# Low-rank products of a mixture-of-experts stage in two fp32r parts, two blocks at once in the row halves of the array

**Trace summary.** The page is one execution under the profiler, slowest core; times in us unless marked ns, Lnnn a source line. Parts: engine busy times, 40 slices in busy tenths (PEclk is TensorE's granted clock), DMA queues, the critical chain, the costliest instruction groups (busy, mean ns, idle before and its releaser), DMA issues.

```text
span 148.5 us, 2161 instructions; the slowest of 8 cores (146.6 to 148.5 us)
## 1 busy us (share of the span) xinstructions
PE 132.9 (89%) x754; PEld 71.7 (48%) x757; DVE 99.5 (67%) x230; ACT 71.9 (48%) x103; POOL 61.2 (41%) x98
## 2 busy tenths in 40 slices
PE   6599999999897999999899989999979999999910
PEld 2134675886443333332233222324738974699900
DVE  2004676796887998686777757195471857999881
ACT  4017504343427767758776778781236015763020
POOL 6899930650635401153842420000057000999230
PEclk9959999999999999999999999999999999999985
DMA  3999400399951222970000000000000000000003
GB/s 107 209 281 338 103 0 0 103 125 121 123 66 55 99 80 46 309 247 2 0 4 0 0 0 0 4 0 0 0 0 4 2 0 0 0 4 0 0 0 141
DMA packets 8008, 9.55 MB, mean 64 GB/s; under 512 B 2045, under 2 KB 5885, under 8 KB 7998
## 3 DMA queue, kind: packets, MB, share of 16 engines
q1 hardware_dynamic: 7566, 9.09, 25.9%
q10 hardware_dynamic: 432, 0.33, 0.9%
HBM read 5.94 MB, written 0.52 MB: 44 GB/s over the span
## 4 chain that ended last, share of the span: by engine, by line
PE 73%; ACT 9%; DVE 7%; DMA 4%; issue 2%; POOL 1%; POOLq 1%; ACTq 0%; DVEq 0%
PE ps L1222 11%; PE ps L1346 8%; PE ps L1210 8%; PE ps L1368 7%; PE ps L1183 6%; ACT QS L579 5%; PE ps L1033 5%; DMA w_dq<-in_attn_Wdq 4%; PE ps L1027 3%; PE ps L1041 2%; PE ps L1103 2%; PE ps L1062 2%; PE ps L1193 2%; DVE nm L824 2%; ACT prob L661 2%
## 5 line engine op out<-in xcount | busy, mean ns | idle before, releaser
L824 DVE TENSOR_REDUCE nm<-ps 128x1 f32<-128x512 f32 x64 | 40.7, 686 | 10.3 <-PE ps L1183 10.3
L661 ACT ACTIVATE prob<-ps 128x1024 f32<-128x1024 f32 x32 | 31.9, 1023 | 9.2 <-PE ps L1210 9.0
L1183 PE MATMUL ps<-KS,QS 96*128 96x512 bf16 x64 | 22.4, 381 | 0.7 <-ACT QS L579 0.6
L1210 PE MATMUL ps<-QS,KS 99*128 99x512 bf16 x64 | 18.9, 381 | 1.5 <-ACT QS L579 1.0
L1222 PE MATMUL ps<-prob,V 128*32 128x512 f32 x128 | 16.8, 604 | 1.1 <-ACT O L579 1.1
L557 POOL TENSOR_TENSOR hid_part<-prob,hid_part 128x512 fp32r<-128x512 f32 x7 | 11.9, 1737 | 11.5 <-ACT hid_part L579 11.5
L460 POOL TENSOR_TENSOR rstd<-vareps,half 128x2 f32<-128x2 f32 x4 | 2.8, 695 | 27.4 <-DVE vareps L731 27.4
L1183 PEld LDWEIGHTS ps<-KS,QS 96*128 96x128 bf16 x64 | 6.2, 96 | 16.1 <-DVE nm L824 10.5
L579 ACT ACTIVATE QS<-ps 3x1024 bf16<-3x1024 bf16 (+1 forms) x11 | 9.5, 862 | 7.9 <-PE ps L1193 5.2
L1048 PE MATMUL ps<-warm 128*128 128x512 bf16 x38 | 12.0, 422 | 1.4 <-DVE warm L718 1.2
L1368 PE MATMUL ps<-w_out_part,hid_part 128*128 128x256 f32 x96 | 12.5, 289 | 0.0
(11 more groups left out here) (189 smaller groups left out, 214.1 us busy)
## 6 DMA issues: line engine op xcount, KB each, us to landing
KS<-k_part SPq DMA_DIRECT2D x12, 128.0 KB, 5.6
QS<-q_part SPq DMA_DIRECT2D x18, 64.0 KB, 2.6
w_i<-in_ffn_WiT SPq DMA_DIRECT2D x1, 1024.0 KB, 7.0
w_out<-in_ffn_WoT SPq DMA_DIRECT2D x1, 1024.0 KB, 9.3
xT<-in_xT SPq DMA_DIRECT2D x2, 256.0 KB, 4.6
ctxT<-in_ctxT SPq DMA_DIRECT2D x1, 512.0 KB, 7.5
x<-in_x SPq DMA_DIRECT2D x1, 512.0 KB, 10.6
out<-x SPq DMA_DIRECT2D x2, 256.0 KB, 2.1
```

Source lines behind the costliest of these rows:

```text
L661: nc.scalar.activation(prob[:, u % PROBS, 2 * i:2 * i + 2, :], ps[:, SC[p % 2]:SC[p % 2] + 2, :], ACT.Exp, scale=SCALE).then_inc(exp_done, 1)
L824: nc.vector.reduce_max(nm[:, g % 2, t, j:j + 1], ps[:, RING_BANK["max", n], :], AX_X, negate=True)\
L1183: nc.tensor.matmul(ps[:, bank, :], QS[0:ROWS, slot(g, j), chunk(t)], KS[0:ROWS, slot(g, j), :], start=True, stop=True).then_inc(mx_done, 1)
L1210: last = nc.tensor.matmul(ps[:, SC[p % 2] + a, :], KS[0:MROWS, head, chunk(kt)], QS[0:MROWS, head, :], start=True, stop=True)
```

**Old kernel.**

| what | us |
|---|---|
| time, median of 3 runs (range) | 151.72 (150.69 to 151.82) |
| the profiled execution's own time | 150.24 |
| its span on the slowest core | 148.5 |
| TensorE busy in the span | 132.9 (89%) |
| VectorE busy | 99.5 (67%) |
| ScalarE busy | 71.9 (48%) |
| GpSimd busy | 61.2 (41%) |

**Task.**

```python
logits = jnp.einsum('bsd,ed->bse', x, Wg) + bg
scores = jax.nn.softmax(logits, axis=-1)
topv, topi = jax.lax.top_k(scores, TOP_K)
w = jnp.sum(jax.nn.one_hot(topi, E, dtype=x.dtype) * topv[..., None], axis=-2)
base = jnp.einsum('bsd,fd->bsf', x, Wi)
lora_low = jnp.einsum('bsd,erd->bser', x, A)
lora = jnp.einsum('bser,efr->bsef', lora_low, B)
h = jax.nn.relu(base[:, :, None, :] + lora)
expert_out = jnp.einsum('bsef,df->bsed', h, Wo)
out = jnp.einsum('bse,bsed->bsd', w, expert_out)
```

**Patch.** The low-rank factors are kept in two fp32r parts (three products of 16 rows, 48 rows in all) and no longer in three bf16 parts (six products, 96 rows). The 48 rows are stored twice, at partitions 0 and 64, and `up_first` and `up_second` now take a pair of blocks, one in each half of the array's rows. `up_second` waits for the relu of both blocks of its pair. The loop over f on TensorE is written out in a new order. VectorE writes the scaled branch back to its PSUM bank, not to SBUF, so a bank is free for `up` only when the sum in `hid` is made. The high part of block 7 is made by ScalarE, not by VectorE. GpSimd makes two parts of `loraB` where it made three, and an fp32r copy of the identity, against which `stack` is transposed by matmuls.

```diff
-        stack = sb("stack", [P, 2, NT, 100], BF16)
-        lowS = sb("lowS", [P, T], BF16)
-        dlS = sb("dlS", [P, T], BF16)
+        stack = sb("stack", [P, 2, NT, P], F32R)
+        lowS = sb("lowS", [P, T], F32R)
+        dlS = sb("dlS", [P, T], F32R)
         hid_part = [sb(f"hid_part{i}", [P, HID, T], F32R) for i in range(2)]
...
+        LORA_PART = (0, 0, 1)
+        LORA_ROWS = len(LORA_PART) * ER
+        LORA_SIDE = (0, P // 2)
...
-            for t, w in enumerate(K_PART):
-                sp.dma_start(lora_k[t * DH:(t + 1) * DH, :], loraB_part[w][:, :]).then_inc(lora_in, 16)
+            for side in LORA_SIDE:
+                for t, w in enumerate(LORA_PART):
+                    sp.dma_start(lora_k[side + t * ER:side + (t + 1) * ER, :].bitcast(F32),
+                                 loraB_part[w][:, :].bitcast(F32)).then_inc(lora_in, 16)
...
-            copy(lowS[0:MROWS, :], ps[0:MROWS, 6, 0:T // 2].bitcast(BF16)).then_inc(low_ready, 1)
...
             hid_high(FC - 2)
+            hid_high(FC - 1)
...
-            then(nc.vector.tensor_copy(terms[:, :, 0:3, :], spread(full, 3)))
-            nc.vector.tensor_tensor(rho[:, :], rho[:, :], rhos[:, :, 0], ALU.subtract)
-            then(nc.vector.tensor_tensor(full, full, terms[:, :, 0, :], ALU.subtract))
-            nc.vector.tensor_copy(rhos[:, :, 1], rho[:, :])
-            then(nc.vector.tensor_copy(terms[:, :, 3:5, :], spread(full, 2)))
-            nc.vector.tensor_tensor(rhos[:, :, 2], rho[:, :], rhos[:, :, 1], ALU.subtract)
-            nc.vector.tensor_tensor(terms[:, :, 5, :], full, terms[:, :, 3, :], ALU.subtract).then_inc(stack_ready, 1)
+            then(nc.vector.tensor_copy(terms[:, :, :, 0, :], spread(full, 4)))
+            nc.vector.tensor_tensor(rhos[:, :, 1], rho[:, :], rhos[:, :, 0].bitcast(F32), ALU.subtract)
+            for side in range(2):
+                last = nc.vector.tensor_tensor(terms[:, :, 2 * side, 1, :], full, terms[:, :, 0, 0, :].bitcast(F32),
+                                               ALU.subtract)
+            last.then_inc(stack_ready, 1)
...
-            nc.vector.tensor_copy(dlS[0:ROWS, :], ps[0:ROWS, 7, 0:T // 2].bitcast(BF16)).then_inc(dl_ready, 1)
...
             for f in range(FC):
                 dve.wait_ge(z2_done, f + 1)
-                nc.vector.scalar_tensor_tensor(t2[:, f % 2, :], ps[:, f % Z, :], 0.0, rho_b, ALU.max, ALU.mult)\
-                    .then_inc(t2_ready, 1)
+                z = ps[:, f % Z, :]
+                nc.vector.scalar_tensor_tensor(z, z, 0.0, rho_b, ALU.max, ALU.mult).then_inc(t2_ready, 1)
                 dve.wait_ge(t2_ready, f + 1)
-                nc.vector.tensor_tensor(hid[:, f, :], hid[:, f, :], t2[:, f % 2, :], ALU.add).then_inc(h_ready, 1)
+                nc.vector.tensor_tensor(hid[:, f, :], z, hid[:, f, :], ALU.add).then_inc(h_ready, 1)
 
             last = FC - 1
-            dve.wait_ge(h_ready, FC)
-            dve.wait_ge(down_done, last - HID + 1)
-            nc.vector.tensor_copy(hid_part[0][:, last % HID, :], hid[:, last, :]).then_inc(last_hi, 1)
-            dve.wait_ge(last_hi, 1)
+            dve.wait_ge(hid_hi, FC)
             nc.vector.tensor_tensor(hid_part[1][:, last % HID, :], hid[:, last, :],
                                     hid_part[0][:, last % HID, :].bitcast(F32), ALU.subtract).then_inc(last_lo, 1)
...
...
             def up(f, halves=(0, 1), parts=(0, 1, 2)):
 
                 if f >= Z:
-                    pe.wait_ge(t2_ready, f - Z + 1)
+                    pe.wait_ge(h_ready, f - Z + 1)
                 ts = slice(halves[0] * T // 2, (halves[-1] + 1) * T // 2)
                 for n in parts:
                     a, w = PARTS[n]
...
                                          x2T_part[a][:, c, ts], start=(n == 0 and c == 0 and halves[0] == 0), stop=False,
                                          skip_group_check=True)
 
-            def up_first(f):
-
-                nc.tensor.matmul(ps[:, f % Z, :], lora_k[0:ROWS, chunk(f)], lowS[0:ROWS, :], start=False, stop=True,
-                                 skip_group_check=True).then_inc(z1_done, 1)
-
-            def up_second(f):
-
-                pe.wait_ge(h1_ready, f + 1)
-                nc.tensor.matmul(ps[:, f % Z, :], lora_k[0:ROWS, chunk(f)], dlS[0:ROWS, :], start=False, stop=True,
-                                 skip_group_check=True).then_inc(z2_done, 1)
+            def up_first(m):
+
+                for f, side in zip((2 * m, 2 * m + 1), LORA_SIDE):
+                    rows = slice(side, side + LORA_ROWS)
+                    nc.tensor.matmul(ps[:, f % Z, :], lora_k[rows, chunk(f)], lowS[rows, :], start=False, stop=True,
+                                     skip_group_check=True).then_inc(z1_done, 1)
+
+            def up_second(m):
+
+                pe.wait_ge(h1_ready, 2 * m + 2)
+                for f, side in zip((2 * m, 2 * m + 1), LORA_SIDE):
+                    rows = slice(side, side + LORA_ROWS)
+                    nc.tensor.matmul(ps[:, f % Z, :], lora_k[rows, chunk(f)], dlS[rows, :], start=False, stop=True,
+                                     skip_group_check=True).then_inc(z2_done, 1)
 
             def down(f, js=range(NT)):
                 for n, (a, w) in enumerate(PARTS):
                     if n == 0:
-                        pe.wait_ge(*((hid_hi, f + 1) if f < FC - 1 else (last_hi, 1)))
+                        pe.wait_ge(hid_hi, f + 1)
                     if n == 2:
                         pe.wait_ge(*((hid_lo, f + 1) if f < FC - 1 else (last_lo, 1)))
                     for j in js:
...
             up(4)
             up(5)
             pe.wait_ge(stack_ready, 1)
-            for k, (bank, rows, done) in enumerate(((6, MROWS, low_done), (7, ROWS, dl_done))):
+            rows = P // 2 + LORA_ROWS
+            for k, (bank, done) in enumerate(((6, low_done), (7, dl_done))):
                 for j in range(NT):
-                    last = nc.tensor.transpose(ps[0:rows, bank, 0:T // 2].bitcast(BF16)[:, chunk(j)],
-                                               stack[:, k, j, 0:rows], identb[:, :])
+                    last = nc.tensor.matmul(ps[0:rows, bank, chunk(j)], stack[:, k, j, 0:rows], identr[:, :], start=True,
+                                            stop=True)
                 last.then_inc(done, 1)
             pe.wait_ge(low_ready, 1)
-            pe.wait_ge(lora_in, 16 * NTERM)
+            pe.wait_ge(lora_in, 16 * 2 * len(LORA_PART))
             up_first(0)
-            nc.tensor.matmul(ps[:, 6, :], selrho[0:MROWS, :], lowS[0:MROWS, :], start=True, stop=True)\
+            nc.tensor.matmul(ps[:, 6, :], selrho[0:LORA_ROWS + 2, :], lowS[0:LORA_ROWS + 2, :], start=True, stop=True)\
                 .then_inc(rho_done, 1)
             up_first(1)
             pe.wait_ge(dl_ready, 1)
-            for f in range(FC):
-                if f + 2 < FC:
-                    up_first(f + 2)
-                up_second(f)
-                if Z <= f + 4 < FC:
-                    up(f + 4)
-                if f >= DOWN_LAG:
-                    down(f - DOWN_LAG)
+            up_second(0)
+            up_first(2)
+            up_second(1)
+            up(6)
+            up(7)
+            up_first(3)
+            up_second(2)
+            down(0)
+            down(1)
+            up_second(3)
+            down(2)
+            down(3)
             for f in range(FC - DOWN_LAG, FC - 2):
                 down(f)
             for js in ((0, 1), (2, 3)):
```

More of the change, by code:

```diff
@@ L111, in decoder_layer @@
         blockmask = sb("blockmask", [P, P])
-        selrho = sb("selrho", [P, P], BF16)
+        identr = sb("identr", [P, P], F32R)
+        selrho = sb("selrho", [P, P], F32R)
         half = sb("half", [P, NT])
@@ L125, in decoder_layer @@
         loraB = sb("loraB", [P, ER * F // P])
-        loraB_part = [sb(f"loraB_part{i}", [P, ER * F // P], BF16) for i in range(NSPLIT)]
-        lora_k = sb("lora_k", [P, F], BF16)
+        loraB_part = [sb(f"loraB_part{i}", [P, ER * F // P], F32R) for i in range(2)]
+        lora_k = sb("lora_k", [P, F], F32R)
         att = sb("att", [P, NT, D])
@@ L203, in decoder_layer @@
         sel = sb("sel", [P, 2, NT, ER])
-        stack = sb("stack", [P, 2, NT, 100], BF16)
-        lowS = sb("lowS", [P, T], BF16)
-        dlS = sb("dlS", [P, T], BF16)
+        stack = sb("stack", [P, 2, NT, P], F32R)
+        lowS = sb("lowS", [P, T], F32R)
+        dlS = sb("dlS", [P, T], F32R)
         hid_part = [sb(f"hid_part{i}", [P, HID, T], F32R) for i in range(2)]
-        x2T, t2 = attT, O
+        x2T = attT
         rho_b = att[:, 0:T // D, :].rearrange("p j n -> p (j n)")
@@ L286, in decoder_layer @@
         t2_ready, h_ready, y_done = sem("t2_ready"), sem("h_ready"), sem("y_done")
-        last_hi, last_lo = sem("last_hi"), sem("last_lo")
+        last_lo = sem("last_lo")
         res_3 = sem("res_3")
@@ L344, in decoder_layer @@
         VALUE_BANK = (OB,) * (NG - 1) + (MB,)
```

(33 more changed lines are left out.)

**Forecast.** TensorE was taken to bound this stretch, almost without a gap up to 140.02 us. 1.8 us saved against 4 us of new waits gave 2 us net slower: 153.7 us, range 151.8 to 155.6.

**Effect.** Run time went up by 4.0%.

The kernel takes 157.31 us (median, 156.41 to 157.89) against 151.20 us before (150.69 to 151.82), 4 runs each: a ratio of 1.0397, 95% interval 1.0324 to 1.0469. It is 6.1 us slower. Now and then an execution of any kernel is some per cent longer, with a lower clock on a whole die; the ratios leave such executions out.

What follows compares the result with a forecast made beforehand.

Steps and rivals of the forecast that it cites:

- The first wait: At the second up_second: relu 3 stands behind block 0's high part on ScalarE, so TensorE idles 2.3 us from about 124.9.
- The second wait: Near 132.2 us: block 3's high part waits for down(0), relus 6 and 7 follow, and TensorE idles another 1 us.
- 4 us of new waits: On TensorE: total claimed for waits added because up_second needs both relus of its pair, set against 1.8 us saved.
- The base products (up) of the last two blocks: The two remaining ups, behind the second up_second: played with the durations of the kernel before, with no fall in clock.
- If the two of a pair run together in the array's halves, half of that, 1.8 us, leaves TensorE: 16 low-rank matmuls of 0.22 us each on TensorE: running a pair's two together saves half their time, 1.8 us.
- The strongest way to the other side: Relus come early enough, not held by high parts; only halved matmuls and shorter VectorE blocks count: 1.7 us faster, 150.0 us.
- VectorE's add from PSUM called off the path: VectorE's sum for hid, reading the branch from PSUM: cheaper, but claimed to lie off the path that sets the time.

**Why the prediction was wrong.**

It forecast 2 us slower, 153.7 us, with 151.8 to 155.6 as its range; measured were 157.31 us, 6.1 us slower. The direction was right; the size was a third, and the time lies outside the range.

The main cause of the outcome: TensorE's new order makes each second low-rank product wait for the relus of two blocks; the array stands for 2.5 us in mid-stage, and during that wait its clock falls to half. Put alone into the kernel before, that order made it 3.5% slower (156.41 us; interval 2.7 to 4.3%), nearly all of the 4.0% of the whole change. The remaining part of the change gives none of this back, since a pair of half-row products between full-row ones saved nothing.

- **The first wait, forecast as 2.3 us of an idle TensorE: right.** 2.48 us were measured. It was put down to ScalarE, which makes the high part of block 0 (the first fp32r part of `hid`), and waits for VectorE's sum for it, before the relu of block 3. With the high parts two places further back in ScalarE's queue the wait was 0.15 us and the kernel took 153.3 us.
- **The second wait, forecast as 1 us: right.** It was 1.25 us, with the high part and the relu in the chain as forecast. The forecast's sum had 4 us of new waits, of which these two make 3.3; what the rest was it did not say. On core 0 the array stood for 4.34 us more than before, 0.81 us of it ahead of the first pair of second low-rank products. So the waits as a whole were sized well.
- **The base products (up) of the last two blocks, behind the first wait, taken at the rate of the kernel before: the step that failed most.** The forecast had full clock in every term. After the wait the granted clock was 0.50, and the twelve matmuls took 5.25 us on core 0 where 2.90 had done, 2.35 us more. With matmuls on zeros in the waits and nothing else changed they took 2.95 us, and the loss shrank from 4.0% to 2.3%, 2.5 us. The Trainium skill, "TensorE: Matmul & The Clock Gate", in the part on HAM oscillation, describes this for a kernel whose groups of matmuls wait for transfers of some 3 to 5 us: each group then starts at the half clock. This trace agrees, 1.00 ahead of the wait and 0.50 behind it, though the wait was for ScalarE and shorter, 2.48 us.
- **"If the two of a pair run together in the array's halves, half of that, 1.8 us, leaves TensorE": mis-sized, the term is about zero.** In the changed kernel at full clock, two pairs took 0.43 and 0.23 us and the 24 matmuls of the two output products (down) behind them 3.05 and not 2.84 us (core 0), so 0.87 us in all for four products that took 0.22 each before, 0.88 us. So the two halves do work at once (0.23 us for the second pair), but each change between half-row and full-row matmuls costs about 0.2 us and takes all of it back. With the fp32r products one by one in the halves, and the order and the branch of the kernel before, a block paid 0.4 us more and the kernel took 154.4 us; the same fp32r data over the full rows took 151.5 us. The Trainium skill, "TensorEngine Tiling (Array Packing)", Key Properties, states that changing the tiling mode drains TensorE. The 0.2 us at each change fit that.
- **"The strongest way to the other side", 150.0 us, with the relus early enough:** with ScalarE's order so changed it was 153.3 us. Both waits shrank as that case assumed, but its saving of 1.8 us was not there, and the clock fell all the same, with no wait longer than 0.81 us.
- **VectorE's add from PSUM called off the path: right for the kernel as changed.** In the changed kernel the sum of block 0 was ready at 124.9 us, and up of block 6, which waits for it, stood behind the second pair until 126.9 us anyway (core 0). Where TensorE came to that up earlier, the wait showed: put alone into the kernel before, the add from PSUM cost 0.6% (151.83 us).

The sum mended, on core 0: 4.34 us more of a standing array where the forecast had 4, and 2.28 us more of a busy one where it had 1.8 us less, together 6.62 us. The busy time is that of the fallen clock (2.35 us for the twelve matmuls) with next to no saving.

What the runs do not settle: with the old order put back, all else of the change kept, the kernel was no faster (157.45 us in its profiled run), because the clock fell then too, on some cores for 10 us and more. The order alone is thus enough for most of the loss, but not the only way to it, and the costs of the parts do not add up. How much of the clock's fall in the changed kernel its half-row products caused was not measured alone. The longer half clock there suggests a part: 6.8 us on all eight cores, where with the order alone one core had 6.8 us, six had half of that and one had none.

**What to carry to other kernels.**

Where a wait is put into a stretch that TensorE bounds, read two prices: the wait, and the matmuls behind it at half clock. A wait for a pair is a wait for what the other engine's queue holds between the two, so look at that queue's order first. And in row halves, two pairs at a time between full-row matmuls gained nothing, at 0.2 us for each change; whether a longer stretch of half-row matmuls pays was not tried.

**What the runs showed of the hardware.**

- Half-row matmuls brought TensorE's clock down where the same work on full rows did not. The closest comparison is the kernel before with fp32r low-rank products, one by one, in its own order. With the products in the row halves four of eight cores fell to 0.50 in the profiled run, one of them within 4 us in which the array was busy for 3.80, and every run had a core with a mean clock of 0.965 or less. With the same data over the full rows none fell, and the lowest mean clock of a core was 0.981. With a wait of about 0.6 us ahead of the base product of block 6 the picture is the same: all eight cores fell with half-row products (the changed kernel with the old order), none with full-row bf16 ones (the branch in PSUM put alone into the kernel before). Why half-row products do this the runs do not show.
- The clock also fell without a long wait. With ScalarE's high parts further back, the changed kernel had waits of 0.81, 0.15 and 0.67 us and no longer one, and the clock fell to 0.50 on all eight cores. Its products were half-row ones too, so the two causes are not told apart there.
- GpSimd's subtraction for the low parts became faster though it was not touched: a mean of 1737 ns before, 1291 ns with VectorE's add reading the branch from PSUM and nothing else changed. The row of that run:

```profile
L557 POOL TENSOR_TENSOR hid_part<-prob,hid_part 128x512 fp32r<-128x512 f32 x7 | 9.0, 1291 | 14.4 <-ACT hid_part L579 14.3
```

  With one of its two operands in PSUM VectorE's add also takes 0.69 us every time, where it had taken 0.97 us in the mean. In all five profiles with the branch in PSUM GpSimd's mean was 1282 to 1292 ns, in the four with it in SBUF 1464 to 1737 ns. That the two engines disturb each other when VectorE reads two SBUF operands fits these numbers, but was not tried by itself.
